# Products with the values in four visits a batch instead of eight, over a ring of three pairs of exponentials

### What is the reference?

```python
h = _layernorm(x) * (1 + ca) + sa
Q1, Q2, K1, K2 = halves of (h @ W_q.T, h @ W_k.T) by head     # 8 features each
A1 = where(causal, Q1 @ K1.T * scaling, -inf);  A2 the same with Q2, K2
attn = softmax(A1) - lam * softmax(A2)
O = attn @ V                                                   # 16 heads, 16 features
O = O / sqrt(mean(O * O) + eps) * rms_scale * (1 - LAMBDA_INIT)
x = x + ga * (O @ W_o.T)
h = _layernorm(x) * (1 + cb) + sb
x = x + gb * ffn(h)     # sum over the 2 best experts: gate * (silu(h @ gw.T) * (h @ uw.T)) @ dw.T
```

### What was edited?

The products with the values of all eight pairs of heads were done one pair a visit, in every odd step. Now two pairs are done in one visit, in steps 1, 5, 9 and 13. The exponentials are held in a ring of three pairs instead of two; the third pair lies in the buffer of the down weights, so the second half of these is loaded after the last product with the values. The transposes of the maxima of the second half of the heads go from step 3 to step 1, right behind that step's visit, and the chain of the batch two before (transposes of its outputs, output projection, scaling, residual, statistics) goes one step later each.

```diff
@@ -57,6 +57,9 @@
 
 SETUP_SILU, SETUP_SCALES, SETUP_LAM, SETUP_ROWS, SETUP_DONE = 3, 4, 6, 17, 23
 WEIGHT_PARTS = 4
+PAIR_RING = 3
+LATE_PARTS = 2
+LATE_WD = (WEIGHT_PARTS - LATE_PARTS) * NE * FF // WEIGHT_PARTS
 ROUTE_TOP, ROUTE_BOTH, ROUTE_CARRY, ROUTE_ROWS, ROUTE_STEPS = 3, 8, 12, 16, 16
 NEWTON = 5
 
@@ -356,7 +359,7 @@
 
         MISC0 = [(ht_ready, 1, 2), (r_ready, 1, 2), (r_ready, 2, 2), (on2_ready, 4, -1),
                  (v_ready, 1, 1), (on2_ready, 1, 0)]
-        MISC1 = [(ont_ready, 1, -2), (attn_scaled, 1, -2), (nmt_ready, 2, 0), (on2_ready, 3, -1),
+        MISC1 = [(nmt_ready, 2, 0), (ont_ready, 1, -2), (attn_scaled, 1, -2), (on2_ready, 3, -1),
                  (h2t_ready, 1, -3), (route, 1, -3), (nmt_ready, 1, 1), (route, ROUTE_CARRY, -3),
                  (on2_ready, 2, 0)]
 
@@ -378,6 +381,12 @@
 
 
 
+        pair_slots = (probs[:, 0], probs[:, 1],
+                      wd[:, LATE_WD:LATE_WD + 3 * BANK].rearrange("p (k c) -> p k c", k=3))
+
+        def pair_slot(b, g):
+            return pair_slots[(b.n * PAIRS + g) % PAIR_RING]
 
         v_view = v[:].rearrange("p a t h k -> p (a t h k)")
         rows_in = v_view[:, 0:RING * 2 * RW].rearrange("p (r t k) -> p r t k", r=RING, t=2)
@@ -848,23 +857,23 @@
                                                  qt[0:ALL_ROWS, slot, h8 - 1 + hh, P:SEQ], start=True, stop=True)
                 m.then_inc(exp_ps.sem, 1)
 
-            def outputs(b, g):
-
-                if g == 0:
+            def outputs(b, q):
+
+                if q == 0:
                     wait(pe, v_ready, b)
-                wait(pe, masked, b, 3 * (g + 1))
-                if g % 2 == 0:
-
-                    wait(pe, ot_ready, b, g // 2) if g else wait(pe, ot_ready, b.plus(-1))
-                for tile in range(NT):
-                    n = SEQ if tile == 0 else P
-                    for j in range(4):
-                        src = (probs[:, g % 2, j // 2, (j % 2) * SEQ:(j % 2 + 1) * SEQ] if tile == 0
-                               else probs[:, g % 2, 2, j * P:(j + 1) * P])
-                        m = nc.tensor.matmul(p_out[32 * j:32 * j + 32, g % 2, SEQ - n:SEQ],
-                                             v[:, b.par, tile, 2 * g + j // 2, :], src,
-                                             start=(tile == 0), stop=(tile == 1))
-                m.then_inc(pv_done.sem, 1)
+                wait(pe, masked, b, 6 * (q + 1))
+                wait(pe, ot_ready, b, q) if q else wait(pe, ot_ready, b.plus(-1))
+                for g in (2 * q, 2 * q + 1):
+                    held = pair_slot(b, g)
+                    for tile in range(NT):
+                        n = SEQ if tile == 0 else P
+                        for j in range(4):
+                            src = (held[:, j // 2, (j % 2) * SEQ:(j % 2 + 1) * SEQ] if tile == 0
+                                   else held[:, 2, j * P:(j + 1) * P])
+                            m = nc.tensor.matmul(p_out[32 * j:32 * j + 32, g % 2, SEQ - n:SEQ],
+                                                 v[:, b.par, tile, 2 * g + j // 2, :], src,
+                                                 start=(tile == 0), stop=(tile == 1))
+                    m.then_inc(pv_done.sem, 1)
 
             def outputs_to_rows(i, b, w, tile, bank, turn):
 
@@ -905,20 +914,22 @@
                         scores_for_max(b1, s, n + 1, 0)
                     if active(b2) and s % 2:
                         scores_for_exp(b2, s, n + 1, 1)
-                    if s % 2:
-                        g = s // 2 - 1
-                        if g >= 0 and active(b2):
-                            outputs(b2, g)
-                        if g < 0 and active(bC):
-                            outputs(bC, g + PAIRS)
+                    if s % 4 == 1:
+                        q = s // 4 - 1
+                        if q >= 0 and active(b2):
+                            outputs(b2, q)
+                        if q < 0 and active(bC):
+                            outputs(bC, PAIRS // 2 - 1)
+                    if s == 1 and active(b2):
+                        max_to_rows(i, b2, 1, 0)
                     if s == 0 and active(bA):
                         mix_free(pe, i, 0, 0)
                         wait(pe, xn_ready, bA)
                         for tile in range(NT):
                             m = nc.tensor.transpose(p_mix[:, 0, tile * P:(tile + 1) * P], xn[:, tile, :], idf[:])
                         m.then_inc(xt_ps.sem, 1)
-                    if s == 1 and active(bW):
-                        mix_free(pe, i, 1, 0)
+                    if s == 2 and active(bW):
+                        mix_free(pe, i, 1, 1)
                         wait(pe, on_ready, bW)
                         for half in range(2):
                             for tile in range(NT):
@@ -929,8 +940,8 @@
                     if s == 1 and active(bA):
                         wait(pe, ht_ready, bA)
                         project(i, bA, 0, 1)
-                    if s == 2 and active(bW):
-                        mix_free(pe, i, 1, 1)
+                    if s == 3 and active(bW):
+                        mix_free(pe, i, 1, 2)
                         wait(pe, ont_ready, bW)
                         for tile in range(NT):
                             for half in range(2):
@@ -938,8 +949,6 @@
                                                      ont[:, half, tile * P:(tile + 1) * P], wo[:, half, :],
                                                      start=(half == 0), stop=(half == 1))
                         m.then_inc(wo_ps.sem, 1)
-                    if s == 3 and active(b2):
-                        max_to_rows(i, b2, 1, 2)
                     if s == 3 and active(bA):
                         project(i, bA, 1, 2)
                     if s == 4 and active(bC):
@@ -1010,9 +1019,10 @@
 
                 g, k = n // 3, n % 3
                 wait(act, exp_ps, b, n + 1)
-                if k == 0:
-                    wait(act, pv_done, b, g - 1) if g >= 2 else wait(act, pv_done, b.plus(-1), PAIRS - 1 + g)
-                nc.scalar.activation(probs[:, g % 2, k, :], p_exp[:, k, :], ACT.Exp, scale=SCALE).then_inc(exp_done.sem, 1)
+                if k == 0 and b.n * PAIRS + g >= PAIR_RING:
+
+                    act.wait_ge(pv_done.sem, b.n * PAIRS + g - PAIR_RING + 1)
+                nc.scalar.activation(pair_slot(b, g)[:, k, :], p_exp[:, k, :], ACT.Exp, scale=SCALE).then_inc(exp_done.sem, 1)
 
             def copy_max(b, w):
                 wait(act, nm_ps, b, w + 1)
@@ -1037,12 +1047,18 @@
                     nc.scalar.activation(lams[:], lams[:], ACT.Exp).then_inc(setup_a, 1)
                 if i.c == 0:
                     act.wait_ge(setup_v, SETUP_DONE)
-                if 0 <= i.c - 2 < 3 * WEIGHT_PARTS:
+                if 0 <= i.c - 2 < 3 * WEIGHT_PARTS - LATE_PARTS:
 
                     w, part = divmod(i.c - 2, WEIGHT_PARTS)
                     at = slice(part * NE * FF // WEIGHT_PARTS, (part + 1) * NE * FF // WEIGHT_PARTS)
                     act.dma_start((w_all[:, 0, at], w_all[:, 1, at], wd[:, at])[w],
                                   (gate_w, up_w, down_w)[w][:, at]).then_inc(ffn_w_loaded, 16)
+                if i.c == NB + 1:
+
+                    act.wait_ge(pv_done.sem, PAIRS * NB)
+                    for part in range(WEIGHT_PARTS - LATE_PARTS, WEIGHT_PARTS):
+                        at = slice(part * NE * FF // WEIGHT_PARTS, (part + 1) * NE * FF // WEIGHT_PARTS)
+                        act.dma_start(wd[:, at], down_w[:, at]).then_inc(ffn_w_loaded, 16)
                 if i.c == 2 + 3 * WEIGHT_PARTS:
                     act.dma_start(rows_sorted[NE * REGION:SORTED_ROWS, :].rearrange("(m p) r -> p m r", p=P),
                                   fill[:].unsqueeze(1).to_broadcast([P, LAST_PADS * FT // P, RW])).then_inc(filled, 16)
@@ -1058,19 +1074,19 @@
                         nc.scalar.activation(ht[:, bA.par, :], p_mix[:, 0, 0:SEQ], ACT.Identity,
                                              bias=sa_t[:, bass.ds(bA.n, 1)], scale=ca_t[:, bass.ds(bA.n, 1)]
                                              ).then_inc(ht_ready.sem, 1)
-                    if s == 1 and active(bW):
-                        wait(act, ont_ps, bW)
-                        nc.scalar.copy(ont[:].rearrange("p a k -> p (a k)"), p_mix[:, 1, :]).then_inc(ont_ready.sem, 1)
+                    if s == 1 and active(b2):
+                        copy_max(b2, 1)
                     if s in (6, 10, 14) and active(b2):
                         copy_outputs(b2, (s - 6) // 4)
                     if s == 2 and active(bC):
                         copy_outputs(bC, 3)
+                    if s == 2 and active(bW):
+                        wait(act, ont_ps, bW)
+                        nc.scalar.copy(ont[:].rearrange("p a k -> p (a k)"), p_mix[:, 1, :]).then_inc(ont_ready.sem, 1)
                     if s == 1 and active(bA):
                         high_part(bA, 0)
```

(21 more changed lines are left out.)

### Where does the old version spend its time?

How to read it: one execution, slowest core, us unless ns; L and a number is a source line. 1 busy time by engine, 2 the same in 40 slices (tenths; PEclk the granted TensorE clock), 3 DMA queues, 4 the chain that set the end, 5 groups by cost and what they waited for, 6 DMA issues and landing times.

```text
span 1467.2 us, 41229 instructions
## 1 busy us (share of the span) xinstructions
PE 1319.9 (90%) x13680; PEld 1076.2 (73%) x13807; DVE 1132.3 (77%) x2853; ACT 954.1 (65%) x2002; POOL 876.0 (60%) x1285
## 2 busy tenths in 40 slices
PE   2799999999999999999999999997379999999983
PEld 1577777777777777777777777764279999999973
DVE  4878888888888888888888888884466666666646
ACT  2377777777777777777777777765245555555540
POOL 3255777677776767777676777767423434343436
PEclk9999999999999999999999999998589999999995
DMA  4444445454454634434344443423511212121219
GB/s 109 116 122 130 134 116 143 125 143 128 130 138 124 148 97 121 124 106 122 96 127 117 108 121 103 114 65 68 92 52 51 56 50 55 47 57 49 56 37 331
DMA packets 168871, 155.10 MB, mean 106 GB/s; under 512 B 20420, under 2 KB 146122, under 8 KB 168693
## 3 DMA queue, kind: packets, MB, share of 16 engines
q1 hardware_dynamic: 148072, 124.53, 32.8%
q0 software_dynamic: 8640, 16.93, 3.8%
q10 hardware_dynamic: 11984, 11.42, 2.8%
HBM read 87.64 MB, written 66.07 MB: 105 GB/s over the span
## 4 chain that ended last, share of the span: by engine, by line
PE 69%; DVE 16%; issue 8%; DMA 3%; POOL 2%; SPq 1%; ACT 1%; DVEq 0%; POOLq 0%; ACTq 0%
PE p_out L864 9%; PE p_mix L518 9%; PE p_exp L488 7%; PE p_max L488 7%; PE p_max L813 6%; PE p_exp L841 5%; PE p_mix L880 4%; DVE mx L1212 4%; PE p_exp L847 4%; PE p_mix L874 4%; PE p_max L821 3%; PE p_max L815 3%; DVE mx L1215 2%; PE p_mix L937 2%; DVE topf L1372 1%
## 5 line engine op out<-in xcount | busy, mean ns | idle before, releaser
L1015 ACT ACTIVATE probs<-p_exp 128x512 f32<-128x512 f32 x768 | 447.8, 603 | 159.9 <-PE p_exp L841 143.0
L1445 POOL TENSOR_SCALAR_AFFINE_SELECT probs<-probs 128x256 f32<-128x256 f32 (+1 forms) x768 | 366.0, 486 | 265.5 <-ACT probs L1015 253.0
L1212 DVE TENSOR_REDUCE mx<-p_max 128x2 f32<-128x512 f32 x512 | 351.1, 687 | 128.6 <-PE p_max L815 127.6
L665 POOL DMA_INDIRECT pair_out<-probs,v x142 | 140.4, 989 | 219.8 <-ACT probs L562 196.1
L813 PE MATMUL p_max<-kt,qt 96*128 96x256 bf16 x1024 | 198.1, 275 | 44.9 <-DVE mx L1212 25.3
L864 PE MATMUL p_out<-probs,v 128*32 128x256 f32 (+1 forms) x4096 | 221.7, 334 | 14.4 <-POOL probs L1445 8.3
L841 PE MATMUL p_exp<-qt,kt 100*128 100x256 bf16 x1024 | 196.0, 273 | 0.0
L864 PEld LDWEIGHTS p_out<-probs,v 128*32 128x32 f32 x4096 | 112.7, 110 | 85.8 <-POOL probs L1445 24.4
L1215 DVE TENSOR_REDUCE mx<-p_max 128x4 f32<-128x512 f32 x256 | 173.0, 676 | 0.4 <-PE p_max L824 0.3
L1455 POOL DMA_INDIRECT rows_sorted<-h,idx x128 | 134.7, 1053 | 40.1 <-issue 19.6
L813 PEld LDWEIGHTS p_max<-kt,qt 96*128 96x128 bf16 x1024 | 87.7, 100 | 91.2 <-DVE mx L1212 25.5
(11 more groups left out here) (168 smaller groups left out, 2775.7 us busy)
## 6 DMA issues: line engine op xcount, KB each, us to landing
qt<-q_parts SPq DMA_DIRECT2D x64, 384.0 KB
q_parts<-part_h SPq DMA_DIRECT2D x96, 128.0 KB, 2.0
kt<-k_parts SPq DMA_DIRECT2D x128, 96.0 KB
v<-rows_sorted SPq DMA_DIRECT2D x71, 130.0 KB, 2.2
q_parts<-part_m SPq DMA_DIRECT2D x64, 128.0 KB, 2.0
kt<-k_parts SPq DMA_DIRECT2D x128, 64.0 KB
kt<-pair_out SPq DMA_DIRECT2D x16, 512.0 KB, 9.0
mods<-mod_rows SPq DMA_DIRECT2D x32, 192.0 KB
```

The lines of the kernel that those rows point to most:

```text
L665: nc.gpsimd.indirect_dma_start(pair_out, bass.IndirectOffsetOnAxis(rows_in[:, j.slot, t, DIM:DIM + 1].bitcast(U32), 0), rows_out[:, j.slot ...
L1015: nc.scalar.activation(probs[:, g % 2, k, :], p_exp[:, k, :], ACT.Exp, scale=SCALE).then_inc(exp_done.sem, 1)
L1212: m = V.reduce_max(mx[:, w, 1, :, h8:h8 + 1].rearrange("p t o -> p (t o)"), p_max[:, bank, :].rearrange("p (t k) -> p t k", t=2), AX.X, ne ...
L1445: G.affine_select(out=blocks, in_=blocks, compare_op=ALU.is_ge, fill=zero, base=0, pattern=[[0, 2 if k < 2 else 4], [1, P]], channel_multi ...
```

### How fast was the old version?

| | |
|---|---|
| time, median of 3 runs | 1466.34 us (1466.12 to 1468.69) |
| profiled execution, span | 1467.2 us |
| attention stage, in full course | about 140 to 1000 us |
| PE busy, 300 to 600 us | 286.72 of 300 us |
| DVE busy, 300 to 600 us | 258.89 of 300 us |
| ACT busy, 300 to 600 us | 228.73 of 300 us |
| POOL busy, 300 to 600 us | 215.97 of 300 us |
| granted TensorE clock, 300 to 600 us | 1.00 |

### Faster or slower?

The edit cost 4.1% of the run time.

The changed kernel took 1527.22 us (median of 4 runs, 1525.31 to 1527.86), the kernel before 1466.37 us: a ratio of 1.0407, 95% interval 1.0392 to 1.0422, that is 4% or about 61 us slower. The granted TensorE clock of the profiled executions is nearly the same, 0.965 after and 0.963 before.

What follows compares the result with a forecast made beforehand. The prediction took VectorE's waits for scores to bound the attention stage: +1.4 + 0.6 - 0.4 - 0.5 = about +1.1 us a batch, taken as 0.8; 32 x 0.8 = 26 us gives 1492 us, range 1458 to 1512.

Steps and rivals of the forecast that it cites:

- the scaling of the batch two before, placed behind the reduction of step 4, holds TensorE up in every batch: Attention step 4: transposes of outputs wait for the scaling and start 1.0 to 1.1 us later, half filled by VectorE.
- The waits of VectorE decide, not TensorE's busy time: Attention stage: VectorE's wait for scores sets the time, about 3.8 us a batch; only what shortens its waits counts.
- The scaling and the double visit of step 5 together make VectorE wait 1.4 us ahead of step 6: Attention steps 4 to 6: VectorE idles about 1.4 us before step 6, where it idled not at all.
- The double visits of steps 1 and 13 add 0.3 us each: Attention steps 1 and 13: double visits add about 0.3 us each, +0.6 in the sum per batch.
- Four entries and exits fewer, half of them, 0.4 us, off the path: Attention stage: four visits fewer save 0.8 us a batch of TensorE time; perhaps half, 0.4 us, shortens VectorE's waits.
- Visits of steps 7 and 11 leaving take away 0.5 us of short waits: Attention steps 7 and 11: moving their visits into later ones takes away short waits, about 0.5 us a batch.
- From 1.1 to 0.8 us, since other engines catch up: Attention stage: the full sum of about +1.1 us a batch is taken as 0.8, other engines catching up during the wait.
- The double visit of step 9 stood in the sum at nothing: Attention step 9: the sum +1.4 + 0.6 - 0.4 - 0.5 has no term for this double visit.
- The terms that stay, 1.4 + 0.6 - 0.5 = 1.5 us: Attention stage, per batch: +1.4 idle before step 6, +0.6 double visits of steps 1 and 13, -0.5 waits at steps 7 and 11.
- The late half of the down weights arrives in time: Before the expert stage: the second half of the down weights, fetched late, should arrive before that stage begins.

Runs made afterwards that it cites:

- the two halves of the change: Double visits alone, and new places alone with eight single visits, each against the kernel before: 1490.11 us (ratio 1.0154) and 1501.42 us (ratio 1.0229).

### Why was the prediction right in direction and wrong in size?

The prediction said slower, 1492 us, at most 1512; the kernel took 1527.22. It named the main cause: **the scaling of the batch two before, placed behind the reduction of step 4, holds TensorE up in every batch.** The transposes that take its PSUM bank waited 0.9 us for it, in 18 of 18 batches from 300 to 900 us, and with the scaling moved ahead of that reduction, nothing else changed, the kernel took 1491.43 us, 35.8 us less. The other 22 us are the double visits: with those alone the kernel took 1490.11 us, and with the ring of three buffers but single visits 1469.58 us against 1468.84 of the kernel before. By what path a double visit costs is read from traces and no run took it apart: VectorE's waits behind the longer burst, short waits of TensorE for ScalarE, and a cast that stretched.

**The step that failed is the reckoning behind the waits.** The forecast added up the new waits of VectorE to about 1.5 us a batch and came from there to 0.8; a batch in full course took 1.92 us more. The 1.12 us between are, to within 0.02, three terms: 0.4 taken off for a saving of TensorE that was in the waits already, 0.3 taken off because other engines would catch up, and 0.44 of VectorE's own instructions and gaps getting longer, which stood in the sum at nothing. With the 0.3 left in the sum the forecast would have been 1501.5 us, still 25.7 short.

Point by point (all in us a batch, means of the batches in full course; a wait is one of VectorE for scores of TensorE, and a pair of steps runs from the start of one even step's reduction to that of the next):

- *The waits of VectorE decide, not TensorE's busy time.* Right in the main. TensorE's busy time fell (286.72 to 266.91 us of the 300 from 300 to 600) while the kernel got slower, and VectorE's waits ahead of reductions rose from 3.80 to 5.28 us a batch. That is 1.48 of the 1.92 us.
- *The scaling and the double visit of step 5 together make VectorE wait 1.4 us ahead of step 6.* Right: 1.27. But VectorE also waited longer ahead of step 4, 2.05 instead of 1.54 us, which the sum did not have: the scaling no longer fills that gap (0.33 us), and the output projection waited 0.33 us for its input. Steps 4 and 5 grew by 1.75 us in all; 1.10 of that went when the scaling was put first, and 0.65 stayed, as much as the double visit is longer.
- *The double visits of steps 1 and 13 add 0.3 us each.* About right: waits of 0.44 and 0.35 us more. Steps 12 and 13 grew by 0.64, since a small routing instruction also took 0.2 us longer there.
- *Four entries and exits fewer, half of them, 0.4 us, off the path.* Wrong in that it came off a second time. TensorE did save (1.44 us for a double visit against 2 x 0.79), but here a saving counts only as a shorter wait of VectorE, and those had been summed already. Where a visit was taken away, VectorE set the pace: in steps 6 and 7 after the change its reductions and other work follow each other without a gap for 2.93 us. Steps 6-7 and 10-11 gave back 0.55 and 0.58 us of a visit's 0.79, and steps 2-3, which got the projection, 0.07. The 0.41 us less in steps 14-15 is no wait saved but one multiplication of the Newton step, `nt`, that took 0.40 us less (see the last section).
- *Visits of steps 7 and 11 leaving take away 0.5 us of short waits.* Under: 0.44 + 0.48 = 0.92, both waits to nothing.
- *From 1.1 to 0.8 us, since other engines catch up.* Wrong, and without a row to go by. Nothing was caught up: the kernel with the scaling put first differs from the changed one by 1.10 us in steps 4 and 5 and by at most 0.02 us in every other pair of steps, and the two halves of the change, measured alone, add up (0.74 + 1.17 us a batch).
- *The double visit of step 9 stood in the sum at nothing.* The visit itself made no wait ahead of step 10. But steps 8 and 9 grew by 0.69 us, by VectorE's own work: 0.56 because the cast of the maxima to 16 bits met an addition of GpSimd (last section), and 0.15 because the last part of the statistics moved there, by two steps and not by one. The cast grew in every kernel with double visits, so this too is a price of the doubling.
- *The terms that stay, 1.4 + 0.6 - 0.5 = 1.5 us, meet the 1.48 us by which VectorE's waits grew.* That is luck in part: 0.13 too much ahead of step 6 and 0.42 too little taken off for steps 7 and 11, against 0.19 missing for steps 1 and 13 and 0.35 missing ahead of steps 3 and 4.
- *The late half of the down weights arrives in time.* Right: with the ring and the late load but single visits the kernel took 1.0005 of the time before.

### What carries over to other kernels?

When a piece is moved one step later on one engine, look at what stands ahead of it in that engine's order and who waits for it: here one instruction behind a reduction that it did not need cost 36 us (32 us with single visits), and ahead of it nothing. Merging bursts on the busiest engine asks whether its partner has buffered work for the longer burst: here the partner had two score banks of 0.6 us each, it waited behind bursts of 1.44 us, and the freed steps could not give the time back, since the partner set the pace there. That a third bank would have helped is not shown. Where one engine's waits are the measure, sum those waits, add what its own instructions gain in length, and take no discount for others catching up unless a row shows the idle time that it would come from.

### What did the runs show of the hardware?

Short instructions of VectorE stretched until an instruction of GpSimd ended. The timeline of the kernel before:

```profile
601.47 0.99 POOL L1445 TENSOR_SCALAR_AFFINE_SELECT probs<-probs 128x256 f32<-128x256 f32 x2
...
601.99 0.51 DVE L1225 CAST nm<-mx 128x32 bf16<-128x32 f32 x1
...
617.33 1.28 POOL L1490 TENSOR_TENSOR o<-on 128x512 f32<-128x512 f32 x1
...
617.93 0.72 DVE L1225 CAST nm<-mx 128x32 bf16<-128x32 f32 x1
...
628.08 0.99 POOL L1445 TENSOR_SCALAR_AFFINE_SELECT probs<-probs 128x256 f32<-128x256 f32 x2
...
628.54 0.59 DVE L1284 TENSOR_TENSOR nt<-root 128x36 f32<-128x36 f32 x1
```

and of the kernel after:

```profile
618.18 1.28 POOL L1509 TENSOR_TENSOR o<-on 128x512 f32<-128x512 f32 x1
618.23 1.28 DVE L1241 CAST nm<-mx 128x32 bf16<-128x32 f32 x1
...
629.60 0.18 DVE L1300 TENSOR_TENSOR nt<-root 128x36 f32<-128x36 f32 x1
```

In step 8 the cast ends 0.04 to 0.05 us after GpSimd's addition in both (618.65 and 618.61; 619.51 and 619.46). Its length is only how early it meets the addition: 0.72 us before, 1.28 after. The cast of step 0 takes 0.51 us, and it too ends behind an instruction of GpSimd, a mask (602.50 and 602.46). Over all seven kernels, from 300 to 900 us, every such cast ended 0.03 to 0.06 us after an instruction of GpSimd; the shortest, with the double visits alone, took 0.28 us. The cast of step 8 took 0.72 us in the four kernels with single visits and 1.22 to 1.28 in the three with double ones.

The multiplication `nt` took 0.59 us beside a mask of GpSimd before, which it outlasted by 0.06 us, and 0.18 after, where the masks ended at 629.68, 0.08 us after it began. The mean of the cast over a batch's two rose from 620 to 884 ns, that of `nt` fell from 586 to 185: a shift of the schedule changed VectorE's work by some tenths of a microsecond in both directions.

The Trainium skill, "SBUF — State Buffer", section "Who interferes with whom", says that VectorE and GpSimd share a port pair under an exclusive lock, that a cast in a mode that uses both ports, and a VectorE instruction with two inputs in SBUF beside a GpSimd instruction that reads SBUF, contend for it, and that "the other fully blocks". By that rule the cast waits for the whole rest of the addition; the trace agrees, to 0.05 us, in both kernels. In which mode the cast ran, no row shows. No run here moved the cast away from the addition, so what that would give back was not measured; against the kernel before it is 0.56 us of steps 8 and 9.
